# Score products of the last batch written as four 32-row strips

## The diff under test

A helper writes one product as four matmuls, each with 32 columns of the stationary operand and a quarter of the output rows, over the same moving operand. In the last batch (`b == B - 1`) both kinds of scores use it; the blocks that the batch before writes ahead for it stay as they are. The semaphore is raised by the last strip.

```diff
+            def strips(out, lhsT, rhs, **flags):
+                for j in range(P // VM):
+                    last = mm(out[j * VM:(j + 1) * VM], lhsT[:, j * VM:(j + 1) * VM], rhs, **flags)
+                return last
...
-            def block_of_scores(par, head, j, first):
+            def block_of_scores(par, head, j, first, product):
...
-                mm(PS[:, 4 + kh, :], QS[0:KR, par, head, qt * P:(qt + 1) * P],
+                product(PS[:, 4 + kh, :], QS[0:KR, par, head, qt * P:(qt + 1) * P],
                    KS[0:KR, par, head, kh * CH:(kh + 1) * CH], start=True, stop=True).then_inc(a_ps, 1)
...
-                block_of_scores(par, ahead % 2 * HG + j // (2 * TB), j, first)
+                product = strips if b == B - 1 else mm
+                block_of_scores(par, ahead % 2 * HG + j // (2 * TB), j, first, product)
...
-                    last = mm(PS[:, 2 * hp + j, :], KS[0:KM, b % 2, head, kt * P:(kt + 1) * P],
+                    last = (strips if b == B - 1 else mm)(PS[:, 2 * hp + j, :], KS[0:KM, b % 2, head, kt * P:(kt + 1) * P],
                               QS[0:KM, b % 2, head, qh * CH:(qh + 1) * CH], start=True, stop=True)
```

## The program it belongs to

```python
xn = _layernorm(x)                       # x: (4, 1024, 128), 8 heads of 16
q, k, v = _lowrank(xh, Uq, Vq, bq), _lowrank(xh, Uk, Vk, bk), _lowrank(xh, Uv, Vv, bv)
scores = jnp.einsum('bqhd,bkhd->bhqk', q, k) / DH ** 0.5
attn = jax.nn.softmax(scores, axis=-1)
out = jnp.einsum('bhqk,bkhd->bqhd', attn, v)
x = x + out + ffn(xn)                    # ffn: router over 8 experts, one shared expert
```

## Where the time went without the edit

| what | value |
|---|---|
| median of 3 runs | 646.55 us (645.59 to 647.37) |
| profiled execution, its own time | 646.89 us |
| span in the profile | 645.2 us |
| PE / PEld busy in the span | 581.9 us (90%) / 231.5 us (36%) |
| DVE / ACT busy in the span | 475.8 us (74%) / 383.9 us (60%) |
| mean of one: score block L816, score L958, value pass L971 | 396, 379, 605 ns |
| last batch with blocks: one unit | 3.15 us (values at 575.68 and 578.82) |
| mean granted TensorE clock, 540 to 598.8 and 600 to 640 us | 1.00, 1.00 |

### One profiled run, no edit

One profiled execution on the slowest core, in us unless ns is written; L12 is line 12 of the kernel. 1 busy time (PEld: TensorE's weight loads), 2 busy tenths in 40 slices (PEclk: granted clock), 3 DMA queues, 4 the chain that ended last, 5 costly groups with the idle time before them and its releaser, 6 DMA issues.

```text
span 645.2 us, 8521 instructions
## 1 busy us (share of the span) xinstructions
PE 581.9 (90%) x2978; PEld 231.5 (36%) x2978; DVE 475.8 (74%) x948; ACT 383.9 (60%) x521; POOL 130.2 (20%) x119
## 2 busy tenths in 40 slices
PE   3886775699799999999999999999999999999996
PEld 2563431256443333333333333333333333322221
DVE  7896777979567878787877787887787788788100
ACT  1653323212257766667776667777767676766895
POOL 6564216277300000000000000000000000067630
PEclk9876775789899999999999999999999999999999
DMA  5199815991100000000273000015710000011240
GB/s 141 49 142 231 271 49 184 156 165 56 28 8 20 15 15 13 17 17 10 60 121 63 14 13 22 13 26 80 117 31 16 17 13 16 11 39 49 51 115 17
DMA packets 44154, 40.17 MB, mean 62 GB/s; under 512 B 6384, under 2 KB 36208, under 8 KB 44112
## 3 DMA queue, kind: packets, MB, share of 16 engines
q1 hardware_dynamic: 40432, 35.30, 26.1%
q0 software_dynamic: 2048, 4.23, 2.6%
q10 hardware_dynamic: 1632, 0.10, 0.2%
HBM read 23.35 MB, written 16.07 MB: 61 GB/s over the span
## 4 chain that ended last, share of the span: by engine, by line
PE 67%; DVE 13%; issue 6%; POOL 5%; ACT 4%; DMA 3%; SPq 1%; ACTq 0%; POOLq 0%
PE PS L971 17%; PE PS L816 17%; PE PS L958 14%; DVE MXP L624 7%; PE PS L928 6%; POOL slot_x L433 5%; PE PS L923 4%; DMA split_scr<-U 2%; PE PS L845 2%; ACT U L547 2%; PE PS L933 1%; PE PS L943 1%; ACT KS L509 1%; PE PS L891 1%; DVE U L677 1%
## 5 line engine op out<-in xcount | busy, mean ns | idle before, releaser
L624 DVE TENSOR_REDUCE MXP<-PS 128x1 f32<-128x512 f32 x512 | 330.0, 686 | 104.3 <-PE PS L816 102.8
L547 ACT ACTIVATE U<-PS 128x1024 f32<-128x1024 f32 x256 | 252.8, 1022 | 66.1 <-PE PS L958 66.0
L816 PE MATMUL PS<-KS,QS 96*128 96x512 bf16 x512 | 192.2, 396 | 31.1 <-DVE MXP L624 27.4
L958 PE MATMUL PS<-QS,KS 99*128 99x512 bf16 x512 | 151.0, 379 | 1.5 <-ACT U L547 0.9
L971 PE MATMUL PS<-U 128*32 128x512 f32 x1024 | 136.4, 605 | 0.4 <-ACT U L547 0.4
L816 PEld LDWEIGHTS PS<-KS,QS 96*128 96x128 bf16 x512 | 49.1, 98 | 180.1 <-DVE MXP L624 156.9
L442 POOL COPY U<-VALL 128x544 f32 (+1 forms) x8 | 5.3, 664 | 386.7 <-PE PS L971 386.6
L958 PEld LDWEIGHTS PS<-QS,KS 99*128 99x128 bf16 x512 | 47.5, 98 | 61.3 <-ACT U L547 20.5
L928 PE MATMUL PS<-WGU,U 128*128 x82 | 45.7, 640 | 0.0
L971 PEld LDWEIGHTS PS<-U 128*32 128x32 f32 x1024 | 20.1, 108 | 47.5 <-issue 41.6
L569 ACT ACTIVATE U<-PS 128x512 f32<-128x512 f32 x16 | 9.6, 597 | 45.0 <-PE PS L891 45.0
(11 more groups left out here) (114 smaller groups left out, 502.5 us busy)
## 6 DMA issues: line engine op xcount, KB each, us to landing
split_scr<-U SPq DMA_DIRECT2D x16, 384.0 KB, 3.8
QS<-split_scr SPq DMA_DIRECT2D x18, 256.0 KB, 5.5
KS<-split_scr SPq DMA_DIRECT2D x18, 256.0 KB, 6.8
slot_x<-QS SPq DMA_DIRECT2D x1, 2795.0 KB, 12.4
U<-slot_x SPq DMA_DIRECT2D x43, 65.0 KB, 1.8
slot_y<-U SPq DMA_DIRECT2D x41, 64.0 KB, 1.5
RES<-in_x_dram SPq DMA_DIRECT2D x8, 256.0 KB, 3.1
QS<-split_scr SPq DMA_DIRECT2D x12, 128.0 KB, 7.8
```

Source lines behind the costliest of these rows:

```text
L547: nc.scalar.activation(PR[:, (v % 2) * 2 + hp], PS[:, 2 * hp:2 * hp + 2, :], ACT.Exp, scale=SCALE).then_inc(p_done, 1)
L624: nc.vector.tensor_reduce(MXP[:, slot, row, j % 2:j % 2 + 1], PS[:, 4 + j % 2, :], AX.X, ALU.max).then_inc(a_max, 1)
L816: mm(PS[:, 4 + kh, :], QS[0:KR, par, head, qt * P:(qt + 1) * P], KS[0:KR, par, head, kh * CH:(kh + 1) * CH], start=True, stop=True).then_i ...
L958: last = mm(PS[:, 2 * hp + j, :], KS[0:KM, b % 2, head, kt * P:(kt + 1) * P], QS[0:KM, b % 2, head, qh * CH:(qh + 1) * CH], start=True, st ...
```

## A guess before measuring

Units with blocks were taken as alternating TensorE and VectorE's maxima, later ones as nearly filled by ScalarE's exponentials. Gains of 2.0 and 1.2 us less 1.6 were netted as about 1.6 to 2: 644.5 us, range 638.5 to 651.5.

## Timing with the edit

About level: a run takes 0.33% less time than it did.

The median is 644.09 us (642.43 to 645.98, 19 runs) against 646.26 us (645.18 to 647.37, 19 runs) before: ratio 0.9967, 95% interval 0.9958 to 0.9976, so about 2.2 us. The profiled execution took 644.17 us with a span of 642.4 us, 2.8 us under that of before. The granted TensorE clock is 1.00 in the last batch in both.

A forecast was written before the change was run, and what follows sets the result against it.

The forecast's parts named there:

- Strips overlap, as the value products do, so a product stays at its streaming time: Score products of the last batch: four strips overlap like the value products, keeping a product near 0.21 us of streaming.
- The change of width around the values costs, and goes: Behind the value products: the first full-width load starts 0.84 us after the load before; its exposed 0.10 us may go.
- 0.1 us for each unit at the end, 2.0 us over 20 units: Last batch after the last score block: gain of 0.1 us a unit, 2.0 us; ScalarE allows at most about 0.14.
- 0.1 us for each of 12 units with blocks, 1.2 us: Last batch while score blocks for the maxima remain: the same gain over 12 units, 1.2 us.
- 0.05 us a unit given back for strips that end later, 1.6 us: Units of the last batch: strips starting one after another end later, losing 0.05 us a unit, 1.6 us.
- Strips bound by issue, 654 us: Strongest way to slower: strips up to 0.057 us apart, products end 0.17 us later, 7.5 us added; slower had 0.26.

## Looking back

### Why the prediction was right

The forecast was 644.5 us from 646.55, because a load of full width, which had waited behind the values, would no longer be exposed. The cause is shown: the change took away the changes of width around the value products. These run as four strips of 32; the score products before and behind them were full-width, and a weight load for another width was not laid under the running matmul as one of equal width is. With all of them 32 wide, the load behind the values starts 0.43 us into them, not 0.99, the step of the values on the chain falls from 0.99 to 0.86 us and that of the block behind them from 0.34 to 0.25. A unit with blocks went from 3.15 to 2.93 us, two units without from 4.17 to 3.95. The kernel went from 646.26 to 644.09 us (ratio 0.9967, 0.9958 to 0.9976).

Three runs, beside which the kernel before took 646.54 us, rule out that strips are cheaper in themselves. With strips for the scores alone, and full-width blocks between them, the kernel took 648.93 us and a unit with blocks 3.36, a change of width costing 0.10 to 0.14 us. With strips for the blocks alone it took 648.73 us and such a unit 3.15; of the 2.2 us that the kernel lost, about 1 isn't accounted for. With halves of 64 rows in all the same places it took 648.48 us, the values' step was 1.00 us again, and the load behind them came 0.99 us after they had started.

Point by point:

- *Strips overlap, as the value products do, so a product stays at its streaming time.* Right: 0.39 us for four strips, 0.61 for eight, at most 0.01 us more than full-width products.
- *The change of width around the values costs, and goes.* Right. The reason given, that a strip's load need wait for its own 32 columns alone, was wrong: loads of equal width start while the values run in those same columns. A line of the Trainium skill (TensorE: Matmul & The Clock Gate, The mechanism, at "What overlaps and what doesn't") says that a load overlaps running matmuls only where its row group differs. The trace differs: the values' load, 128 rows deep, starts with the matmul of 96 rows before it, at 574.64.
- *0.1 us for each unit at the end, 2.0 us over 20 units.* The size was right where the stage is undisturbed, 0.11 us a unit, and capped by ScalarE as said, whose exponentials fill 3.77 of 3.95 us. Over the 20 units 1.2 us came, not 2.0, as units with other work, such as the output's, gave little or nothing.
- *0.1 us for each of 12 units with blocks, 1.2 us.* Too small: 1.6 us came. Seven undisturbed units gained 0.22 us each, 1.5 us; of the other five one gained 0.20 and the rest nothing. Only the change of width behind the values had been priced, by its exposed 0.10 us load; the one ahead of them lies on the chain as well.
- *0.05 us a unit given back for strips that end later, 1.6 us.* Wrong: at most 0.01 us. What was given back is another thing, not foreseen: 0.32 us in the last unit of the batch before, where strips of the new batch stand among full-width blocks (4.54 to 4.86 us). With strips for the blocks alone that unit took 4.54 us, with strips in every batch 4.63.
- *Strips bound by issue, 654 us.* It did not come about: the four strips of a product start within 0.01 us of each other, not 0.17 (574.637 to 574.648), and the changed kernel shows no step that a later end of its strips lengthened by more than 0.01 to 0.02 us.

So the number came out partly by luck. The terms add up to 1.6 us (2.0 + 1.2 less 1.6), and the forecast took 2, the upper end of its 1.6 to 2; the trace shows 2.5 (1.2 + 1.6 less 0.3) and the medians 2.2. The gain at the end had been put 0.8 us too high, that with blocks 0.4 too low and the give-back 1.3 too high, so the errors partly cancelled, and taking the upper end hid part of the rest.

### What to carry to other kernels

Where a stream of matmuls holds some in strips, count the changes of width in the order of issue: each cost 0.10 to 0.14 us here, as the next weight load isn't hidden. Either write the neighbours at the same width, all of them, or leave all alone; half of it made this kernel slower (ratios 1.0034 and 1.0041) than none. Work that stays at full width among the strips takes the gain back, as the expert matmuls did: strips in all four batches gave 645.01 us, not measurably better than strips in one.

### What the runs showed of the hardware

Weight loads were laid under the running matmul where both had the same width: 128 columns (loads at 576.83 with a matmul of the same start, before), 64 (577.92 and 577.92, with halves) and 32 (574.64 and 574.64, with strips). They weren't between 128 and 32 or between 64 and 32, in either direction: into the values the first matmul came 0.31 us after that of the block ahead, for 0.22 at equal width, and behind the values the load came 0.99 us after their start, for 0.43. Whether the array empties at such a change or only the load is held back, these traces don't tell. Four bf16 strips of 512 columns ran side by side in 0.39 us, the time of one.
